# Norm from VectorE's moments, last measurement in one piece, output products at the end, weight sums and the values' load at other times

**Trace summary.** One profiled execution on the slowest core, in us unless ns is written; L12 is line 12 of the kernel. 1 busy time (PEld: TensorE's weight loads), 2 busy tenths in 40 slices (PEclk: granted clock), 3 DMA queues, 4 the chain that ended last, 5 costly groups with the idle time before them and its releaser, 6 DMA issues. The chain is left out here.

```text
span 773.5 us, 10273 instructions
## 1 busy us (share of the span) xinstructions
PE 703.8 (91%) x4344; PEld 551.8 (71%) x4344; DVE 413.2 (53%) x590; ACT 245.7 (32%) x349; POOL 128.7 (17%) x93
## 2 busy tenths in 40 slices
PE   6979999999999568989999999899999999987791
PEld 5758887878878467868946864786488548887760
DVE  4643352551133635395601389548946892689437
ACT  3461210212255426444311323223312431342213
POOL 1440040330268253706000000000000000000000
PEclk9999999999999899999999999999999999998997
DMA  6554246640131892750063510441076006600001
GB/s 246 185 197 176 98 187 247 212 169 0 35 143 42 243 222 81 169 159 2 8 266 117 210 56 1 163 169 49 0 274 257 1 0 240 250 1 1 1 0 55
DMA packets 19406, 95.34 MB, mean 123 GB/s; under 512 B 2320, under 2 KB 2576, under 8 KB 12832
## 3 DMA queue, kind: packets, MB, share of 16 engines
q1 hardware_dynamic: 16032, 82.61, 31.8%
q10 hardware_dynamic: 3328, 12.08, 3.9%
HBM read 74.74 MB, written 19.94 MB: 122 GB/s over the span
## 5 line engine op out<-in xcount | busy, mean ns | idle before, releaser
L562 PE MATMUL bank<-R_split 128*128 128x512 f32 x1008 | 233.8, 392 | 8.6 <-issue 6.2
L562 PEld LDWEIGHTS bank<-R_split 128*128 128x128 f32 x1008 | 189.2, 189 | 51.2 <-issue 12.0
L754 PE MATMUL bank<-R 128*128 128x256 f32 x768 | 171.2, 385 | 7.0 <-ACT R L920 7.0
L754 PEld LDWEIGHTS bank<-R 128*128 128x128 f32 x768 | 147.4, 193 | 28.7 <-ACT R L920 8.4
L735 PE MATMUL bank<-R,ring 64*128 64x512 f32 x512 | 111.0, 591 | 0.0
L735 PEld LDWEIGHTS bank<-R,ring 64*128 64x128 f32 x512 | 49.2, 187 | 59.5 <-issue 59.4
L1327 POOL TENSOR_TENSOR R_split<-ring,R_split 128x1024 fp32r<-128x1024 f32 x17 | 43.5, 2580 | 126.2 <-ACT R_split L808 110.6
L1122 DVE COPY R<-bank 128x512 f32<-128x512 f32 x16 | 11.1, 692 | 62.0 <-PE bank L562 59.5
L930 ACT ACTIVATE sq<-bank 128x512 f32<-128x512 f32 x20 | 11.8, 588 | 94.1 <-PE bank L754 80.0
L688 PE MATMUL bank<-R 64*64 64x128 f32 x1024 | 30.5, 277 | 9.1 <-issue 6.5
L1152 DVE TENSOR_REDUCE ring<-sq 128x16 f32<-128x256 f32 x32 | 13.4, 420 | 46.6 <-POOL sq L1343 46.6
(11 more groups left out here) (154 smaller groups left out, 807.8 us busy)
## 6 DMA issues: line engine op xcount, KB each, us to landing
R<-weight_sums SPq DMA_DIRECT2D x22, 1024.0 KB, 5.0
R<-in_wint SPq DMA_DIRECT2D x21, 1024.0 KB, 5.1
weight_sums<-R SPq DMA_DIRECT2D x20, 512.0 KB, 3.4
values<-R ACTq DMA_DIRECT2D x16, 512.0 KB, 2.6
R<-values SPq DMA_DIRECT2D x8, 1024.0 KB, 19.1
ring<-in_w2r SPq DMA_DIRECT2D x2, 1024.0 KB, 6.6
ring<-in_wv SPq DMA_DIRECT2D x2, 1024.0 KB, 7.5
ring<-in_w2i SPq DMA_DIRECT2D x2, 1024.0 KB, 7.4
```

The lines of the kernel that those rows point to most:

```text
L562: mm = pe.matmul(dst, lhs[x], rhs[y], start=start and n == 0, stop=stop and n == 2)
L754: mm = pe.matmul(bank(key)[:, n * EC:(n + 1) * EC], A[:, q, k, at:at + P], wp_[place][:, n, k, :], start=k == 0, stop=k == KD - 1)
```

**Starting point.**

| | us |
|---|---|
| time, median of 3 runs (lowest to highest) | 776.49 (776.23 to 777.46) |
| the profiled execution's own time | 775.27 |
| its span in the profile | 773.5 |
| TensorE matmul busy (share of the span) | 703.8 (91%) |
| VectorE busy | 413.2 (53%) |
| ScalarE busy | 245.7 (32%) |
| GpSimd busy | 128.7 (17%) |

**Task.**

```python
sr, si = enc(real weights), enc(imag weights)        # gelu(layernorm(x @ W1.T)) @ W2.T -> (B, N, D)
q, k, v = complex heads of sr, si                    # v: (B, H, N, HD)
w = softmax(sqrt(ar**2 + ai**2 + 1e-8) * HD**-0.5)   # 4 x 4 for each row and head
attn_r = (w @ vr) @ Wo_r.T + bo_r ; attn_i = (w @ vi) @ Wo_i.T + bo_i
R = einsum('bnd,ned->bne', attn_r, Wr) - einsum('bnd,ned->bne', attn_i, Wi)
I = einsum('bnd,ned->bne', attn_r, Wi) + einsum('bnd,ned->bne', attn_i, Wr)
f = cos(phase between slots i and j) * strength[..., None]
sup_r = einsum('bijd,bjd->bd', f, R) ; sup_i = einsum('bijd,bjd->bd', f, I)
norm = sqrt(sum(sup_r**2 + sup_i**2, -1) + 1e-8)
sup_r, sup_i = sup_r / norm, sup_i / norm
mr = sup_r @ Mr.T - sup_i @ Mi.T ; mi = sup_r @ Mi.T + sup_i @ Mr.T
amp = sqrt(mr**2 + mi**2)
out = gelu(layernorm(amp @ post_W.T + post_b))
```

**Modification.** The sum of squares for the norm was made by a square in ScalarE and 16 matmul instructions against a column of ones; now `bn_stats` of the superposition before its transpose, `bn_aggr` and mean² + var give it in VectorE. The last quarter's measurement was two steps, one for each half of D; now it is one, and its first two products wait only for the transposes. The list's end has another order, with "post" tiles in turn with "pos". Five of the ten weight sums are added at other steps, the values' first half is loaded after the second score group, and the value bias's load is issued by ScalarE inside "encT". "inter" loops over k outside n, and waits for each k's evacuation.

```diff
-            steps += [("supT", u - 1), ("form", bt - 1, 0), ("form", bt - 1, 1)]
+            steps += [("supT", u - 1), ("form", bt - 1, 0), ("form", bt - 1, 1), ("moments", u - 2), ("moments", u - 1)]
...
-    return steps + [("meas", 0), ("evac", 0), ("supT", u), ("form", last, 0), ("cosines", u + 1), ("meas", 1), ("evac", 1), ("square", 0),
-                    ("meas_first",), ("meas", 2), ("amp", 0), ("super", u + 1), ("square", 1), ("evac", 2), ("supT", u + 1), ("amp", 1),
-                    ("form", last, 1), ("meas_last",), ("square", 2), ("amp", 2), ("evac", 3), ("post", 0), ("post", 1), ("norm", last), ("square", 3),
-                    ("pos", 0), ("amp", 3), ("pos", 1), ("post", 2), ("post", 3), ("pos", 2), ("norml", 0), ("norml", 1), ("norml", 2),
-                    ("out", 0), ("out", 1), ("out", 2), ("pos", 3), ("norml", 3), ("out", 3)]
+    steps += [("meas", 0), ("evac", 0), ("cosines", u + 1), ("meas", 1), ("supT", u), ("evac", 1), ("square", 0), ("form", last, 0),
+              ("super", u + 1), ("meas", 2), ("supT", u + 1), ("form", last, 1), ("amp", 0), ("evac", 2), ("square", 1), ("amp", 1),
+              ("meas", last), ("square", 2), ("amp", 2), ("moments", u), ("moments", u + 1), ("norm", last), ("evac", last), ("square", last)]
+    steps += [("post", 0), ("pos", 0), ("amp", last), ("post", 1), ("pos", 1), ("norml", 0), ("out", 0), ("norml", 1), ("out", 1)]
+    return steps + [("post", 2), ("pos", 2), ("norml", 2), ("post", 3), ("pos", 3), ("out", 2), ("norml", 3), ("out", 3)]
...
-                            ("qk", 0, 1, 0), ("qk", 1, 0, 0), ("qk", 1, 0, 1), ("qk", 1, 1, 1), ("qk", 2, 0, 1)]):
+                            ("qk", 0, 1, 0), ("qk", 1, 1, 0), ("qk", 1, 1, 1), ("qk", 2, 1, 0), ("qk", 2, 1, 1)]):
...
                         if u == 7:
+                            full(sp, ("score", 1, GQ - 1, 1))
                             values(0)
...
-                        if q < 2:
-                            read_of(pe, ("attn", bt, KD - 1, q))
-                        else:
+                        if q == 2:
                             pe.wait_ge(sem("as_ready"), 2 * (bt + 1))
-                        for n in range(2):
-                            at = (2 * np_ + n) * P
-                            for k in range(KD):
-                                mm = pe.matmul(bank(key)[:, n * EC:(n + 1) * EC], A[:, q, k, at:at + P], wp_[place][:, n, k, :], start=k == 0, stop=k == KD - 1)
+                        for k in range(KD):
+                            if q < 2:
+                                read_of(pe, ("attn", bt, k, q))
+                            for n in range(2):
+                                at = (2 * np_ + n) * P
+                                mm = pe.matmul(bank(key)[:, n * EC:(n + 1) * EC], A[:, q, k, at:at + P], wp_[place][:, n, k, :],
+                                               start=k == 0 and n == 0, stop=k == KD - 1 and n == 1)
...
-                    for j in range(2 * KD):
-                        mm = pe.matmul(bank(key)[:, 0:2], nsq[:, j // KD, j % KD, :], ones[:, 0:2], start=j == 0, stop=j == 2 * KD - 1)
...
                 if s == "meas":
                     (bt,) = a
-                    pe.wait_ge(sem("form_ready"), 2 * (bt + 1))
-                    measure(bt, range(KD))
-                if s == "meas_first":
...
-                if s == "meas_last":
...
+                    pe.wait_ge(sem("in_m"), 48)
+                    for q in range(3):
+                        key = ("meas", bt, q)
+                        begin(key)
+                        pe.wait_ge(sem("form_ready" if q == 2 else "st_ready"), 2 * (bt + 1))
+                        for k in range(KD):
...
                     for b in range(BT):
                         full(act, ("encT", b))
+                        if b == 1:
+                            act.wait_ge(sem("z_out0"), 16)
+                            act.dma_start(vb[:, 0], zd[0:1].to_broadcast([P, N, 512])).then_inc(sem("in_vb0"), 16)
...
-                    full(act, ("enc", BT - 1))
-                    act.wait_ge(sem("z_out0"), 16)
-                    act.dma_start(vb[:, 0], zd[0:1].to_broadcast([P, N, 512])).then_inc(sem("in_vb0"), 16)
...
-                    act.activation(nsq.rearrange("p r k b -> p (r k b)"), X[bt][:, 0:1024], ACT.Square).then_inc(sem("nsq_ready"), 1)
...
+                if s == "moments":
+                    (u,) = a
+                    dve.wait_ge(sem("sup_done"), u + 1)
+                    dve.bn_stats(moments(u, 1), sup_of(u).rearrange("p r e -> p (r e)")).then_inc(sem("moments_ready"), 1)
                 if s == "norm":
...
-                    full(dve, ("norm", bt))
-                    dve.tensor_scalar(x, bank(("norm", bt))[:, 0:1], 1e-8, None, ALU.add).then_inc(sem("norm_read"), 1)
+                    mean, var = small[:, 76 + 2 * bt:77 + 2 * bt], small[:, 77 + 2 * bt:78 + 2 * bt]
+                    dve.wait_ge(sem("moments_ready"), 2 * (bt + 1))
+                    step(dve.bn_aggr(small[:, 76 + 2 * bt:78 + 2 * bt], moments(2 * bt, 2)), "norm_v")
+                    step(dve.scalar_tensor_tensor(t, mean, mean, var, ALU.mult, ALU.add), "norm_v")
+                    dve.tensor_scalar(x, t, 2.0 * D, 1e-8, ALU.mult, ALU.add).then_inc(sem("norm_x"), 1)
```

More of the change, by code:

```diff
@@ L166, in tiles_of @@
         return [(("attn", *a, et, r), "ai_ready" if r else "ar_ready", 1) for et in range(KD) for r in range(2)]
-    if s == "inter" or s == "meas" or s == "meas_last":
-        key = (s, *a) if s != "meas_last" else ("meas", BT - 1)
-        return [((*key, 0), "i_ready", 1), ((*key, 1), "r_ready", 1), ((*key, 2), "common_ready", 1)]
+    if s == "inter" or s == "meas":
+        return [((s, *a, 0), "i_ready", 1), ((s, *a, 1), "r_ready", 1), ((s, *a, 2), "common_ready", 1)]
     if s == "supT":
         return [(("supT", *a), "st_ready", 1)]
-    if s == "norm":
-        return [(("norm", *a), "norm_read", 1)]
     if s == "post":
@@ L267, in build @@
         two = sb("two", [P, 1])
-        ones = sb("ones", [P, 2])
-        small = sb("small", [P, 64])
+        small = sb("small", [P, 84])
         rnorm = sb("rnorm", [P, BT])
@@ L318, in build @@
         prow = R3[:, 4096:5632].rearrange("p (j f) -> p j f", j=3)
-        nsq = R3[:, 6144:7168].rearrange("p (r k b) -> p r k b", r=2, k=KD)
         Ms = [R3[:, 8192 + 2048 * j:10240 + 2048 * j].rearrange("p (k o) -> p k o", k=KD) for j in (0, 1, 2)]
@@ L420, in sup_of, with moments @@
             return RIs[u % 3].rearrange("p r n e -> p (r n e)")[:, 0:2 * EC].rearrange("p (r e) -> p r e", r=2)
+        def moments(u, k):
+            return small[:, 64 + 6 * (u % 2):64 + 6 * (u % 2 + k)]
         def S(bt):
@@ L437, in chunks @@
             return range(2 * ec, 2 * ec + 2)
[L439 to L443, removed]
         def measured(eng, bt):
@@ L571, in merge @@
                 mm.then_inc(sem("tile_full"), 1)
[L573 to L585, removed]
             for st in steps:
@@ L764, in _ @@
                     mm.then_inc(sem("tile_full"), 1)
[L765 to L769, removed]
-                    for j in range(2 * KD):
-                        mm = pe.matmul(bank(key)[:, 0:2], nsq[:, j // KD, j % KD, :], ones[:, 0:2], start=j == 0, stop=j == 2 * KD - 1)
-                    mm.then_inc(sem("tile_full"), 1)
                 if s == "meas":
                     (bt,) = a
-                    pe.wait_ge(sem("form_ready"), 2 * (bt + 1))
-                    measure(bt, range(KD))
-                if s == "meas_first":
-                    pe.wait_ge(sem("form_ready"), 2 * BT - 1)
-                    measure(BT - 1, chunks(BT - 1, 0))
-                if s == "meas_last":
-                    pe.wait_ge(sem("form_ready"), 2 * BT)
-                    measure(BT - 1, chunks(BT - 1, 1))
+                    pe.wait_ge(sem("in_m"), 48)
[4 more added lines that the diff above has]
+                        for k in range(KD):
+                            rhs = form(bt)[:, k, :] if q == 2 else S(bt)[:, q, k, :]
+                            for o in range(KD):
+                                mm = pe.matmul(bank(key)[:, o * P:(o + 1) * P], Ms[q][:, k, o * P:(o + 1) * P], rhs,
+                                               start=k == 0 and o == 0, stop=k == KD - 1 and o == KD - 1)
+                        mm.then_inc(sem("tile_full"), 1)
                 if s == "post":
@@ L796, in _ @@
             act.dma_start(xs[:], xT).then_inc(sem("in_x"), 16)
-            act.wait_ge(sem("ones_ready"), 2)
+            act.wait_ge(sem("flag_ready"), 1)
             act.activation(small[:, 60:61], two[:], ACT.Copy).then_inc(sem("act_begun"), 1)
@@ L958, in _ @@
                     act.activation(S(bt)[:, :, 2 * ec:2 * ec + 2, :], bank(("supT", u)).rearrange("p (r j b) -> p r j b", r=2, j=2), ACT.Copy).then_inc(sem("st_ready"), 1)
[L959 to L965, removed]
```

(16 more changed lines are left out.)

**Estimate beforehand.** TensorE was taken as the limit, but for holes, up to 658.31 us, then VectorE's chain. Terms of 15 + 9.5 + 8 + 5 - 1 = 36.5 us gave 740.0, stated as 741 us, range 733 to 751.

**Outcome.** New time over old: 0.9497, so faster.

The changed kernel takes 736.86 us (median of 4 runs, 734.02 to 742.05) against 776.36 us (median of 4, 775.81 to 777.46): a ratio of 0.9497, with a 95% interval of 0.9442 to 0.9552. The forecast was 741 us with a range of 733 to 751.

A forecast was written before the change was run, and what follows sets the result against it.

The forecast's parts named there:

- The front half: Up to the attention, TensorE works without a break except for a few holes; closing them gives 15 us.
- The longest hole: Transpose waiting for VectorE's softmax, queued behind additions; with the weight sums two steps later it closes: 8 us.
- The hole in the second score group: TensorE's stop of 4.97 us while 4 MB of values land; loading them behind these scores takes 4 us off.
- The early one: Before the GELUs, ScalarE stands 6.6 us behind the value bias's round trip and TensorE loses 5.57; 3 us counted.
- The quarters: Back half while TensorE is the limit: 5.5 us from the norm's matmuls and 4 us from waits for the attention's evacuation.
- the norm's matmuls go: 5.5 us: Back half: the norm's matmuls, 1.84 us a quarter, three before 658.31 us, leave TensorE, saving 5.5 us.
- The moments themselves: Back half: the moments for the new norm were to fall into VectorE's idle time; no separate size given.
- mostly vanish: 7.0 us of waits for the attention's evacuation mostly go, but the third product waits for VectorE's sum: 4 us.
- The end's order: At the end, waits of 4.46 us for a bank and 3.96 us for a form shrink; some 8 us less.
- about 1.5 us of waiting remains: At the end, the second measurement runs while VectorE works, leaving TensorE about 1.5 us of waiting.
- The tail: Behind the last measurement the norm is ready, the last evacuation and amplitude exposed: 5 us less, 1 back for longer norm chain.
- The other side: Transfers collide in the third score group, the one-piece measurement idles TensorE, all gains return: 779 us; chance of slower 0.02.

The follow-up runs named there:

- the front half's moves: Kernel before with only the weight sums, the values' load and the value bias's load at their new places: 757.02 us against 776.85, ratio 0.9742.

**Why the prediction was right, and where its terms were not.**

**The main cause of the 39.5 us: TensorE lost its holes, and with the holes the slow matmuls behind them.** Idle time of TensorE went from 69.7 to 46.0 us, the norm's instructions (7.4 us) went, and the remaining 10 us are the same matmuls done in less time, as the granted clock rose from 0.971 to 0.990. The forecast of 741 us was 4 us above the measured 736.86, inside its range. Put back one at a time, the interaction's new loop is worth 9.5 us of the changed kernel and the end's new order 10.8; the front half's moves, alone on the kernel before, gave 19.8. The direction and the places were right. The price of a hole was not, the split in the quarters was not, and one wait came out four times as long as forecast. The profiled run of the changed kernel is its fastest (734.02 us), so the 10 us are its best case.

*The front half, forecast at 15 us from three holes.* In the two traces the first attention begins at 384.67 and 364.26 us, 20.4 us sooner, and the front half's moves alone took the kernel before from 776.85 to 757.02 us. The holes were the right ones, the term was too small. The longest hole, 8.13 us, was counted as 8; but the 24 matmuls behind it took 7.10 us at a granted clock of 0.78, and 5.71 us where there is no hole. The hole in the second score group, 4.97 us, was counted as 4; it went to 1.14, and its 111 matmuls from 4.67 to 3.28 us. The early one came out as forecast: 3.0 us at 46.14 against 49.11. A smaller wait for the third softmax, 1.74 us, was overlooked. So two slow restarts of 1.4 us each and that wait make most of what was missing; another 1.3 us are chance, as the 288 matmuls behind the GELUs took 65.6 us in this trace, but 67.2 us with the front half's moves alone, against 66.9 before.

The Trainium skill, "TensorE: Matmul & The Clock Gate", Part 1, says that 1.2 GHz is the default and that activity releases the clock to 2.4 GHz. The trace agrees: behind a wait of 6.34 us the changed kernel's matmuls began at a granted clock of 0.50 of full speed, and its long runs stand at 1.00; the stretches of 0.69 to 0.79 behind the front's holes lie between the two levels.

*Why the score group stopped.* The prediction put this hole down to 4 MB of values in flight, and credited the load's new line with closing it. The first is borne out, the second is not. With two weight sums put back before the softmax, and the values' load behind the group, the group's 256 matmuls ran without a stop at a DMA busy share of 0.02. With the load ahead of it as well, TensorE stopped 5.25 us behind the 145th matmul, and the time rose from 744.29 to 750.59 us. The DMA share was 1.03 in that stop, but a high share alone is not what makes it long: in the changed kernel it was 1.05 in a stop of 1.14 us, with other transfers in flight. With the load alone put back to its old line nothing changed (737.26 us), as it was then issued at 264.14 us, behind the stop and too late to be in the way. So the load's new line earns nothing where the sums stand now. The new place of the sums already keeps the load out.

That it is TensorE's code that waits behind the data is inferred: the stop comes at the same instruction in seven of the eight kernels traced (the eighth has none), names no releaser, and the profile has a queue of the kind "instruction" with 34 packets and 0.56 MB. No run showed the code's own transfer arriving late. The Trainium skill, "Runtime: NRT & Kernel Launch", Instruction fetch mechanics, says that an engine fetches its instructions in blocks through a DMA queue of its own while it executes, and calls the cost mostly hidden. If the stop is such a fetch, the trace agrees where the DMA engines are nearly idle (no stop at a share of 0.02), and differs with the values in flight (5.25 us).

*The quarters, forecast at 9.5 us: 5.5 for the norm's matmuls and 4 for the waits at the interaction.* The traces have 7.9 us from the first attention to the first measurement, near the sum, but the split failed, and that the sum came near is luck. With the interaction's old loop put back alone (all of the attention's evacuation awaited before the first product), the kernel took 746.34 us, 9.5 us more. The step "the norm's matmuls go: 5.5 us" took busy time off TensorE's stretch as if nothing else ended there. With the old loop, the kernel without the norm's matmuls needs 297.8 us for the quarters, and the one with them 295.9: without them the waits for ScalarE's evacuation come to 11.3 us, against 7.0, and slower matmuls follow the longer waits. ScalarE begins those evacuations only behind the cosines, which VectorE's chain sets. The moments themselves (`bn_stats`) do fall into VectorE's idle time, as forecast, but the rest of the new norm stands in that chain: it takes 1.6 us where the old took 1.1, and ScalarE began the third quarter's evacuation at 538.65 us, against 538.17 with the norm in TensorE. The new loop starts when the first of four parts is evacuated, and so can use the time that was freed. The step "mostly vanish" failed as well: the waits changed their names (4.3 us for VectorE's sum, 2.2 us at the transposes, 6.5 of 7.0), and what the loop saves shows against the kernel that has already lost its norm (11.3 us of waits to 6.5). What the new loop would give with the norm still in TensorE was not run.

*The end's order, forecast at "some 8" us.* The forecast's own terms (4.46 + 3.96 - 1.5 + 1.99) make 8.9. From the first measurement to the first output product the kernel took 60.5 us before and 53.5 after, 7.0 us less, in part by another path. The two waits of 4.46 and 3.96 us went, as forecast, but "about 1.5 us of waiting remains" failed: 6.34 us remained for the last superposition, and 0.78 for its evacuation. VectorE's chain sets the time there: the last superposition was ready 39.1 us behind the start of the first measurement, and 39.8 us before the change. At full clock the second and third measurement took 10.8 and 11.05 us, where 96 such matmuls had taken 12.3 and 12.6, so TensorE came about 3 us sooner to a chain that had gained 0.7. By that working (an estimate) even the old speed would have left some 4 us of waiting, so the faster matmuls explain only part of the miss. With the old order put back alone the kernel took 747.65 us, 10.8 us more. That is more than the 7.0 and the 1 us of the tail, as the old order without the norm's matmuls needs 62.9 us up to the first output product and not 60.5: TensorE again came sooner to a wait, which grew from 1.99 to 4.27 us.

*The tail, forecast at 5 us less and 1 back.* From the first output product to the end of the span it is 6.0 us shorter (32.4 to 26.4). With the old order put back, but the norm still from the moments, it was 27.5. So 4.9 us are the norm no longer queued behind two output products (VectorE stood 6.63 us there), and about 1 us is the order. The longer chain of the norm, priced at 1 us here, costs next to nothing: its sum is done at 705.90 us, when the last measurement ends.

*The other side.* It was feared that the transfers would collide in the third score group and that the measurement in one piece would idle TensorE. The third score group ran its 256 matmuls unbroken. The one piece did leave TensorE idle, 6.34 us and 0.78 behind it, but in place of three waits that came to 10.4 us.

**What to carry to other kernels.**

Price a hole in TensorE at its length and the slow matmuls behind it: 1.4 us each for the front's two holes of 5 and 8 us. With the interaction's old loop, three waits of 2.5 to 2.9 us were followed by 144 matmuls that took 37.7 us, and 33.2 us with the new loop. Taking matmuls out of a stretch only pays if the next wait moves along, so ask what the engine will meet when it arrives sooner; here 5.5 us of removed matmuls gave nothing with the wait behind them left whole. And look at what TensorE does while a long load is in flight: the same 4 MB of values went with a stop of 5 us in a group of some 36 matmuls a microsecond, and with one of 0.66 us beside matmuls that come at 4 a microsecond. That the rate of instructions is the reason was not tested.

**What the runs showed of the hardware that was not expected.**

The slow restart behind the same hole is not the same each time. The 288 matmuls behind the GELUs follow a hole of 2.6 us in every kernel that has the value bias's load at its new place, and are the same instructions. Here they are in the changed kernel with two weight sums put back before the softmax, then in the one with the values' load put back to its old line:

```profile
46.15 67.15 PE L555 MATMUL bank<-R_split 128*128 128x512 f32 x288 [2.58 <-issue]
```

```profile
46.14 65.53 PE L554 MATMUL bank<-R_split 128*128 128x512 f32 x288 [2.60 <-issue]
```

That is 1.6 us from nothing that the two differ in, as their edits act only later. The changed kernel's four runs lie 8 us apart, with mean granted clocks from 0.990 (734.02 us) to 0.977 (742.05 us), and the two between (736.12 us at 0.985, 737.6 at 0.984) fall in the same order. The changed kernel's best run is thus partly luck of the clock, and the median says more.
